# Query copies by 8 three-dimensional transfers per unit instead of 32, and the denominator's constant added by ScalarE

## The edit

The loads of the rotated copies are put together: for each of the four heads one transfer brings four neighbouring rotations (rows LIN - 3 to LIN, one row further for each copy) and another brings four that lie four rows apart. The copies thereby lie in the opposite order, so the products of the keys are formed in that order too, and the group with the weight A moves from 384:416 to 96:128. The sum of the denominator and its constant, an addition by VectorE before, is an activation of ScalarE with the constant as bias, between the denominator's matmul and VectorE's reciprocal; ScalarE's square of a later query chunk follows it in the same loop.

```diff
-SHIFTS = (0, 1, 2, 3, 4, 8, 12, 16)
...
+        sc4 = sb("sc4", [P, 1])
...
-        shf = sb("mx_shf", [P, 2, len(SHIFTS), QC])
+        shf = sb("mx_shf", [P, 2, 8, QC])
...
+        s_dn = c.sem("mx_s_dn")
...
+            nc.gpsimd.memset(sc4[:, :], SC4)
...
-                for k, s in enumerate(SHIFTS):
-                    for h in range(4):
-                        sp.dma_start(shf[h * HC:(h + 1) * HC, i % 2, k, 0:w],
-                                     c.q_dram[half * 4 + h, LIN - s:LIN - s + HC, n:n + w]).then_inc(s_shf[i % 2], 16)
+                for h in range(4):
+                    at, src = slice(h * HC, (h + 1) * HC), c.q_dram[half * 4 + h]
+                    near = bass.AP(tensor=src.tensor, offset=src.offset + (LIN - 3) * N + n, ap=[[N, HC], [N, 4], [1, w]])
+                    far = bass.AP(tensor=src.tensor, offset=src.offset + n, ap=[[N, HC], [4 * N, 4], [1, w]])
+                    sp.dma_start(shf[at, i % 2, 0:4, 0:w], near).then_inc(s_shf[i % 2], 16)
+                    sp.dma_start(shf[at, i % 2, 4:8, 0:w], far).then_inc(s_shf[i % 2], 16)
...
-                for lo, hi, by in ((0, 384, 2 * A), (384, 416, A), (416, 512, 2 * A)):
+                for lo, hi, by in ((0, 96, 2 * A), (96, 128, A), (128, 512, 2 * A)):
...
-            for i in range(2, NI):
-                square_q(i)
+            for i in range(NI):
+                w = CHUNKS[items[i][0]][1]
+                act.wait_ge(s_den, i + 1)
+                if i >= 2:
+                    act.wait_ge(s_yn, i - 1)
+                nc.scalar.activation(rden[:, i % 2, 0:w], bank[4 + i % 2][:, 0:w], ACT.Identity,
+                                     bias=sc4[:, 0:1]).then_inc(s_dn, 1)
+                if i + 2 < NI:
+                    square_q(i + 2)
...
-                    near = bass.AP(tensor=one.tensor, offset=one.offset + LIN, ap=[part, [KEXT, H0], [-1, 4], [1, HC]])
-                    far = bass.AP(tensor=one.tensor, offset=one.offset + LIN - 4 * (b + 1),
+                    near = bass.AP(tensor=one.tensor, offset=one.offset + LIN - 3, ap=[part, [KEXT, H0], [1, 4], [1, HC]])
+                    far = bass.AP(tensor=one.tensor, offset=one.offset + 4 * b,
...
-                dve.wait_ge(s_shf[i % 2], (i // 2 + 1) * 4 * len(SHIFTS) * 16)
+                dve.wait_ge(s_shf[i % 2], (i // 2 + 1) * 8 * 16)
...
-                dve.wait_ge(s_den, i + 1)
-                link(v.tensor_scalar(d, bank[4 + i % 2][:, 0:w], SC4, None, ALU.add))
+                dve.wait_ge(s_dn, i + 1)
...
-                    pe.wait_ge(s_rd, i - 1)
+                    pe.wait_ge(s_dn, i - 1)
```

## What the kernel has to compute

```python
q = q * scale
v1 = concatenate([ones, v], axis=-1)
qn = normalize(q) * (scale * temperature)
kn = normalize(k) * scale
vN = v1 / N
kv_mod = einsum('bhni,bhnj,bhne->bhije', kn, kn, vN)
kv = einsum('bhnd,bhne->bhde', kn, vN)
vsum = sum(vN, axis=-2)[:, :, None, :]
y = A * einsum('bhni,bhnj,bhije->bhne', qn, qn, kv_mod) \
    + scale ** 2 * einsum('bhnd,bhde->bhne', qn, kv) + scale ** 4 * vsum
y_norm, y = (y[..., :1], y[..., 1:])
y = y / y_norm
out = transpose(y, (0, 2, 1, 3)).reshape(B, N, H * D) @ Wproj.T + bproj
```

## Where the time went without the edit

| | us |
|---|---|
| time, median of 3 runs | 3413.59 (3405.34 to 3413.8) |
| the profiled execution's own time | 3407.52 |
| its span in the trace | 3405.7 |
| busy in the span: TensorE (PE) | 2388.4 (70%) |
| VectorE (DVE) | 1819.2 (53%) |
| GpSimd (POOL) | 1524.7 (45%) |
| ScalarE (ACT) | 1139.5 (33%) |

### One profiled run, no edit

How to read it: one execution, slowest core, us unless ns; L and a number is a source line. 1 busy time by engine, 2 the same in 40 slices (tenths; PEclk the granted TensorE clock), 3 DMA queues, 4 the chain that set the end, 5 groups by cost and what they waited for, 6 DMA issues and landing times. The chain is left out here.

```text
span 3405.7 us, 47652 instructions
## 1 busy us (share of the span) xinstructions
PE 2388.4 (70%) x11969; PEld 1729.5 (51%) x11969; DVE 1819.2 (53%) x3475; ACT 1139.5 (33%) x3305; POOL 1524.7 (45%) x1539
## 2 busy tenths in 40 slices
PE   4610000299999988977874777769999999855997
PEld 1510000155555546654333666657777777744665
DVE  7600000255555545956995555467777777466332
ACT  0000000155555542513331000036666666531333
POOL 2877777577777750000000000047777777101554
PEclk6555555599999998978897888879999999757999
DMA  3100000266666670001112333255666666223333
GB/s 132 43 6 6 6 6 6 90 205 204 202 205 201 204 171 8 0 18 30 37 37 54 68 68 68 56 176 179 183 182 179 183 182 176 39 99 102 58 56 48
DMA packets 178615, 338.36 MB, mean 99 GB/s; under 512 B 50792, under 2 KB 113499, under 8 KB 178008
## 3 DMA queue, kind: packets, MB, share of 16 engines
q1 hardware_dynamic: 109912, 197.39, 19.0%
q0 software_dynamic: 68608, 139.81, 16.4%
HBM read 244.06 MB, written 92.96 MB: 99 GB/s over the span
## 5 line engine op out<-in xcount | busy, mean ns | idle before, releaser
L555 POOL DMA_INDIRECT e_g<-y_rows,e_idx x464 | 476.9, 1028 | 208.4 <-issue 125.6
L1960 ACT ACTIVATE e_ohs<-e_oh,rec 128x125 f32<-128x125 f32 x1392 | 453.8, 389 | 269.9 <-PE bank L2040 173.7
L555 POOL DMA_INDIRECT g<-z_rows,idx_ring x464 | 456.0, 983 | 157.6 <-issue 127.8
L310 POOL DMA_INDIRECT rec_sorted<-rec_ring,row_ring x416 | 423.0, 1017 | 134.7 <-issue 121.9
L2040 PEld LDWEIGHTS bank<-e_prod,e_ohs 128*125 128x125 f32 x2784 | 379.6, 189 | 26.6
L2040 PE MATMUL bank<-e_prod,e_ohs 128*125 128x128 f32 x2784 | 382.3, 274 | 0.0
L762 PE MATMUL bank<-ident,e_attr 128*32 128x128 f32 x116 | 33.6, 290 | 492.7 <-DVE e_w L705 471.8
L1885 PE MATMUL bank<-mx_work,mx_bd 128*128 128x250 f32 (+1 forms) x832 | 219.6, 433 | 129.5 <-DVE mx_work L1729 129.5
L2036 PE MATMUL bank<-e_prod,e_oh 128*125 128x256 f32 x928 | 301.6, 407 | 0.0
L1948 POOL MEMSET e_nil<- 1x512 bf16 x1 | 0.5, 514 | 669.9 <-POOLq L1361 669.9
L794 PE MATMUL bank<-g,oh 128*125 128x257 f32 x928 | 291.7, 417 | 4.8 <-ACT g L670 4.6
(11 more groups left out here) (416 smaller groups left out, 4401.6 us busy)
## 6 DMA issues: line engine op xcount, KB each, us to landing
w_rows<-e_wout SPq DMA_DIRECT2D x116, 512.0 KB, 3.1
e_w<-w_rows SPq DMA_DIRECT2D x116, 512.0 KB, 3.7
mx_shf<-q_rows SPq DMA_DIRECT2D x768, 31.2 KB, 1.8
ex_w<-in_L_ffn_W SPq DMA_DIRECT2D x16, 512.0 KB, 9.8
rec<-rec_sorted SPq DMA_DIRECT2D x2, 3712.0 KB, 12.0
g<-z_rows,idx_ring POOLq DMA_INDIRECT x464, 2.9
e_g<-y_rows,e_idx POOLq DMA_INDIRECT x464, 3.4
rec_sorted<-rec_ring,row_ring POOLq DMA_INDIRECT x416, 2.1
```

The lines of the kernel that those rows point to most:

```text
L310: nc.gpsimd.indirect_dma_start(out=c.rec_dram, out_offset=bass.IndirectOffsetOnAxis(ap=row_ring[h][0:n, u:u + 1], axis=0), in_=rec_ring[h] ...
L555: nc.gpsimd.indirect_dma_start(out=slots[h * HALF + u], out_offset=None, in_=table, in_offset=bass.IndirectOffsetOnAxis(ap=idx_ring[h][:, ...
L1960: r = nc.scalar.activation(ohs[:, u % 4, d, :], oh[:, u % (2 * OG), :], ACT.Copy, scale=flat(rec, j)[:, R_SH + 1 + d:R_SH + 2 + d])
```

## Forecast, written ahead of the run

SyncE's issuing bounds the stage, then TensorE: 260 + 6 + 8 + 12 us makes 286 us, taken as 280 us instead of 411 us, 131 us less. Predicted 3282 us, range 3252 to 3315, faster with 0.91.

## Timing with the edit

Change in run time: -4.7%.

The changed kernel takes 3249.29 us (median of 4 runs, 3245.17 to 3249.45) against 3409.93 us before, a ratio of 0.9527 with a 95% interval of 0.9515 to 0.9539.

What follows compares the result with a forecast made beforehand.

Steps and rivals of the forecast that it cites:

- SyncE's issuing: In the copies' stage, 32 issues per unit at 421 ns each, nearly back to back, set a period of 15.8 us.
- The costs of the new transfers: Per unit, eight larger transfers are issued by SyncE at 434 ns each, 3.5 us in all.
- The DMA engines' work: Per unit of the stage, bytes and pieces stay the same: 4.9 us at full use, not the limit.
- The slow case that the prediction feared: New transfers spread over a quarter of the DMA engines: 20 us per unit, kernel about 3515 us; slower given 0.05.
- TensorE's term: TensorE's work in the whole stage: 260 us when busier, down from 283 us at a clock of 0.85.
- 12 us for hand-overs: In the stage, TensorE waits 0.5 us per unit for VectorE's additions, 12 us in all.
- the addition of the constant by ScalarE: Per unit, takes 0.4 us off VectorE and nothing off the path, since the reciprocal still waits for it.
- Start and end: Of the stage: 6 us for the first copies in place of 16.1 us, and 8 us at the end.
- some of the waits hidden: In the stage's sum, some hand-overs are hidden, so 280 us is taken instead of 286 us.

## Review

### Why the prediction had the right mechanism and too small a gain

**The main cause: SyncE's issuing was the limit, and that was read rightly.** The prediction said that SyncE's 32 issues, one behind the other, set the period of a unit (one of the 26 rounds of the stage), that each of eight larger transfers would be issued in about the time of a small one, and that TensorE would then set the pace. In the trace of before SyncE started a transfer every 0.475 us, 15.2 us for 32, and the stretch from the first to the last matmul of the products took 383.8 / 25 = 15.4 us per full unit. With 32 transfers put back the changed kernel took 3400.71 us (ratio to before 0.9988) and VectorE waited 216.6 us for copies; with the same 32 transfers issued half by SyncE and half by ScalarE it took 3238.77 us (ratio 0.9513), no slower than with the whole change (3249.29 us, ratio 0.9527). With the 8 transfers, but the addition left to VectorE, it took 3246.99 us (ratio 0.9536), so the transfers carry the gain. So neither the number of transfers nor their size held the kernel up, but one engine issuing all of them. The Trainium skill, DMA: Bandwidth & Descriptors, section "Issuing engines are not separate DMA queues", says that starting transfers on several engines saves only the sequencer's time to initiate them, and calls that time usually small beside the transfer itself. The run with two issuers agrees with the first; against the second, the saving was worth 162 us here (3400.71 - 3238.77).

**The costs of the new transfers were right.** Each was forecast at 434 ns, by one other transfer of the trace, and took 432 ns; started about 0.475 us apart, eight take 3.8 us against the 3.5 us forecast. The DMA engines' work was forecast at 4.9 us per unit and was 0.48 x 234.3 / 25 = 4.5 us. The slow case that the prediction feared, transfers on a quarter of the DMA engines at 20 us per unit, did not come.

**The step that failed is the size of TensorE's term.** The prediction took 260 us for TensorE's work, between its 283 us before and what a higher clock might give. It measured 234.3 us, at a granted clock of 0.99, almost wholly at the upper level of 2.4 GHz; before, with a pause in every unit, the clock was 0.85 on the average. That is 25.7 us of the error. The trace of before allowed a better size: it had a burst of 32 matmuls in 7.03 us, at a clock of 1.00, and one in 8.77 us, whose first 3.48 us, after a pause of 6.85 us, were at 0.50; a TensorE that never stops runs them like the faster one (6.92 us after). When VectorE was given useless work, so that TensorE paused in every unit though the 8 transfers stayed, the clock fell to 0.87 and the same matmuls took 267.7 us, in a single run. So from the first to the last matmul of the products the gain has two parts, 102.3 us of idle time that went and 47.2 us by which the same matmuls became faster; the prediction counted the first but for 12 us, and half of the second. The Trainium skill, TensorE: Matmul & The Clock Gate, section "HAM oscillation — how this bites in real kernels", describes a matmul kernel that drops to the lower clock in its waits for transfers; these traces agree (0.50 after the pause of 6.85 us), and show the same for waits on VectorE (0.50 after a pause of 6.49 us).

**Charging 12 us for hand-overs was a second miss, of the same sign.** The prediction put 0.5 us per unit for TensorE waiting for VectorE's additions. TensorE was busy for 234.28 of 234.30 us: none was left. This is close, as VectorE's products were ready less than 0.1 us ahead of TensorE's weight load for them in a unit of the trace. The prediction also said that the addition of the constant by ScalarE takes nothing off the path, since the reciprocal still waits for it. That holds in about half of the units (VectorE waits for ScalarE 14 times, 18.0 us in all). In a unit where VectorE first waits for a projected chunk, ScalarE makes the addition meanwhile, so the reciprocal no longer has to wait for it. But this explains little of the miss: with VectorE adding again, TensorE's weight loads waited in ten more units, 0.46 us each, its matmuls stood still for 0.6 us in all, and the stretch took 237.6 us. So by single traces this half of the change is worth about 3 us of the stage, which the times (ratio 0.9536 against 0.9527, with overlapping intervals) don't resolve.

**The sum again, with what was measured.** Start and end were put at 6 + 8 = 14 us and were 11.5 + 4.9 = 16.4 us, since the first products stand between the first copies and the first burst. Forecast: 260 + 12 + 14 = 286 us, taken as 280 us with some of the waits hidden. Measured: 234.3 + 0 + 16.4 = 250.7 us. Against the 409.2 us of before that is 158.5 us less, within 0.4 us of the difference of the spans (158.1 us).

### What to carry to other kernels

Look at the issuing queue first when an engine waits for transfers while the DMA engines are a third busy: where transfers start back to back, and the time from one start to the next times their number makes up the period (here 32 x 0.475 = 15.2 us of 15.4 us), fewer and larger ones, or a second issuer, are worth trying; both paid here. When a change takes away the pauses of TensorE, count the gain twice: the idle time, and the matmuls themselves at the speed of the fastest burst in the trace. The mean clock of the whole span hides this (0.827 before, 0.837 after); take it by stretch.

### What the runs showed of the hardware

- Issue time hardly depends on how many pieces a transfer has here: 432 ns by the median for 128 pieces of 1000 bytes against 421 ns for 32, both from SyncE, and 0.47 to 0.48 us from one start to the next in a row of either. ScalarE issued the 32 pieces in 443 ns. The larger transfers landed 3.1 to 3.3 us after issue by the median, the smaller 1.8 us; with the larger ones VectorE waited for a landing in the first unit only.
- The pieces stayed at 1000 bytes throughout (500 in the half-size last chunk). With 624 transfers fewer, the packets under 512 bytes fell from 50792 to 40808, by 9984, which is 16 for each transfer. The Trainium skill, Perfetto Trace Analysis, section "What "DMA-bound" means", counts an issuing engine whose track is solid with transfers as one of the limits, and recommends large descriptors for it; the first is what the trace of before shows (86 transfers in 40.81 us without a gap), while here more pieces of the same size in one transfer, or a second issuer, were enough.
- 1130 to 1133 recorded matmul instructions took 281.5, 267.7 and 234.3 us of busy time, at granted clocks of 0.85, 0.87 and 0.99. Busy time of TensorE isn't a fixed cost that can be carried over from a trace with pauses.
